# Decoder layer on one core: a table of urgencies in the planner, and the last expert's sums, layer norm and store of batch 1 in two halves

## The edit

First, `schedule()` breaks ties by way to the end plus a number from a new table `EARLY`: a positive number in it makes a task more urgent, a negative one less. It acts only between stages that can begin at the same time. The table has 62 entries, for tasks of all parts of the kernel.

Second, the last expert of batch 1 is no `F2` task but two `FL` tasks of 256 tokens (two tiles of 128) each: eight matmuls, then two sums. Its layer norm and store are the tasks `LE` and `OE`, one for each half. In `LE` the root of variance plus epsilon is taken on ScalarE and the reciprocal on VectorE, where GpSimd took a power before. `RO` runs one root on a single column after the last silu. Batch 0's end stays as it was.

```diff
           "MT": (1, 1), "OT": (1, 1), "ONT": (1, 1), "OP": (1, 1), "XT": (1, -1), "CQ": (2, 1), "LG": (1, 1),
-          "RT": (1, 2), "XS": (1, 2), "F2": (1, 1)},
+          "RT": (1, 2), "XS": (1, 2), "F2": (1, 1), "FL": (1, 1)},
     "A": {"A": (1, 1), "F1": (1, 1), "R1": (1, 2), "R3": (1, 1)},
...
             [(1, ("F1", (f,)))] + ([(1, (("F2", (f // 2 - 2,)), 0))] if f >= 4 else []))
-        if f % 2:
+        if f % 2 and f < FT - 1:
             add("F2", (f // 2,), [("PE", 1.76), ("DVE", 0.95)], [("F3", (f,)), ("W2", ())], [(1, ("GATE", (1,)))])
-    for b in range(B):
-        add("LN", (2, b), [("DVE", 1.2), ("POOL", 1.3)], [("F2", (E - 1,)) if b else ("YC", ())])
-        add("LNX", (2, b), [("DVE", 1.05)], [("LN", (2, b))])
-        add("OUT", (b,), [("SP", 0.6)], [("LNX", (2, b))], after=2.0)
+    add("LN", (2, 0), [("DVE", 1.2), ("POOL", 1.3)], [("YC", ())])
+    add("LNX", (2, 0), [("DVE", 1.05)], [("LN", (2, 0))])
+    add("OUT", (), [("SP", 0.6)], [("LNX", (2, 0))], after=2.0)
+
+    add("RO", (), [("ACT", 1.5)], [(("F1", (FT - 1,)), 1), (("R1", (NT - 1,)), 1)])
+    for h in range(2):
+        add("FL", (h,), [("PE", 0.95), ("DVE", 0.55)], [("F3", (FT - 2,)), ("F3", (FT - 1,)), ("W2", ()), ("F2", (E - 2,))])
+        add("LE", (h,), [("DVE", 0.65), ("ACT", 0.25), ("DVE", 0.75)], [("FL", (h,)), ("RO", ())])
+        add("OE", (h,), [("SP", 0.6)], [("LE", (h,))], after=2.0)
     return table
...
                 begin = max([begin] + [ends[k] + LATENCY[engine[k]] for k in held])
-            score = (begin, -way[key])
+            score = (begin, -way[key] - early(item))
             if best is None or score < best[0]:
...
 
+EARLY = {
+    ('A', 11): -36, ('A', 14): -9, ('A', 3): 80, ('A', 5): -7, ('A', 8): 65, ('A', 9): -52, ('B', 0): -26, ('B', 10): 139,
+    ('B', 11): 8, ('B', 12): 6, ('B', 5): 107, ('CV',): -8, ('F1', 1): -10, ('F1', 14): -29, ('F2', 0): -16, ('F2', 4): -9,
+    ('F3', 1): -3, ('F3', 9): -15, ('LN', 2, 0): -44, ('MP', 9): 13, ('MT', 1): -63, ('MT', 2): 28, ('MT', 4): -30,
+    ('MT', 9): -75, ('ONT', 0, 1): -45, ('OP', 0, 0): -52, ('OP', 0, 1): 67, ('OP', 1, 1): -73, ('OT', 7): -57,
+    ('PV', 1): -25, ('PV', 12): -48, ('PV', 15): -62, ('PV', 2): -26, ('PV', 4): 12, ('R1', 10): -72, ('R1', 12): -12,
+    ('R1', 13): 22, ('R1', 3): -2, ('R1', 4): -18, ('R1', 5): -23, ('R1', 7): -4, ('R2', 11): 3, ('R2', 12): -39,
+    ('R2', 14): 39, ('R2', 9): -34, ('R3', 12): 14, ('R3', 14): -12, ('R3', 4): -36, ('R3', 5): 9, ('R3', 8): -9,
+    ('SC', 2): -4, ('SC', 3): -10, ('SK', 0, 3): -10, ('SK', 1, 0): -23, ('SQ', 0, 0, 1): -42, ('SQ', 0, 0, 2): 11,
+    ('SQ', 0, 1, 0): -24, ('SQ', 1, 0, 0): -27, ('U', 1, 'k'): -28, ('U', 1, 'v'): -42, ('VH', 0): 27, ('XS', 3): -75,
+}
+
+
+def early(item):
+    kind, args = item
+    return EARLY.get((kind,) + (args[:1] if kind in ("A", "B", "PV", "MK") else args), 0.0)
+
 SEND = 1.2
...
         tile_u = sb("tile_u", [1, 16], U32)
-        sb("unused", [128, 232])
+        stats_e = sb("stats_e", [128, QT, 6])
+        mv_e = sb("mv_e", [128, QT, 2])
+        rstd_e = sb("rstd_e", [128, QT])
+        root = sb("root", [128, 1])
+        sb("unused", [128, 195])
 
...
                 elif kind == "OUT":
-                    b, = args
-                    sp.wait_ge(s_x, 4 + b + 1)
-                    sp.dma_start(out_d[b].rearrange("(i p) d -> p i d", p=128), x_tok[:, b, :, :]).then_inc(s_out, 16)
-            sp.wait_ge(s_out, 16 * B)
+                    sp.wait_ge(s_x, 5)
+                    sp.dma_start(out_d[0].rearrange("(i p) d -> p i d", p=128), x_tok[:, 0, :, :]).then_inc(s_out, 16)
+                elif kind == "OE":
+                    h, = args
+                    sp.wait_ge(s_xe, h + 1)
+                    sp.dma_start(out_d[1].rearrange("(i p) d -> p i d", p=128)[:, 2 * h:2 * h + 2, :],
+                                 x_tok[:, 1, 2 * h:2 * h + 2, :]).then_inc(s_out, 16)
+            sp.wait_ge(s_out, 16 * 3)
 
...
                     last.then_inc(j_full, 1)
+                elif kind == "FL":
+                    h, = args
+                    ps = bank(JOB[item])
+                    fill_done(pe, "B", [("F3", (FT - 2,)), ("F3", (FT - 1,))])
+                    for i in (2 * h, 2 * h + 1):
+                        for f in (FT - 2, FT - 1):
+                            last = nc.tensor.matmul(ps[:, 128 * i:128 * i + 128], hid[:, f % 4, 128 * i:128 * i + 128],
+                                                    w2[:, 128 * f:128 * f + 128], start=f == FT - 2, stop=f == FT - 1)
+                    last.then_inc(j_full, 1)
                 elif kind == "RT":
...
                     nc.scalar.activation(silu[:, f % 2, :], psA[a % SIZE["A"]][:, :], ACT.Silu).then_inc(a_done[a % SIZE["A"]], 1)
+                elif kind == "RO":
+
+                    nc.scalar.activation(root[:, :], c32[:, C_ONE + 1:C_ONE + 2], ACT.Sqrt)
+                elif kind == "LE":
+                    h, = args
+                    act.wait_ge(s_mve, h + 1)
+                    nc.scalar.activation(rstd_e[:, 2 * h:2 * h + 2], mv_e[:, 2 * h:2 * h + 2, 1], ACT.Sqrt,
+                                         bias=c32[:, C_ONE + 1:C_ONE + 2]).then_inc(s_sqe, 1)
                 elif kind == "XS":
...
                     for i in range(QT):
-                        last = nc.vector.bn_stats(stats[:, i, :], (z if args != (2, 1) else z2)[:, i, :])
+                        last = nc.vector.bn_stats(stats[:, i, :], z[:, i, :])
                     link(last)
...
                     for i in range(QT):
-                        last = nc.vector.tensor_scalar(x_tok[:, b, i, :], (z if n < 5 else z2)[:, i, :], mv[:, i, 0:1], rstd[:, i:i + 1], ALU.subtract, ALU.mult)
+                        last = nc.vector.tensor_scalar(x_tok[:, b, i, :], z[:, i, :], mv[:, i, 0:1], rstd[:, i:i + 1], ALU.subtract, ALU.mult)
                     last.then_inc(s_x, 1)
...
 
-                    if not marked:
+                    if item not in marked:
                         marked.append(item)
...
                     nc.vector.tensor_tensor(hid[:, f % 4, :], psB[h % SIZE["B"]][:, :], silu[:, f % 2, :], ALU.mult).then_inc(b_done[h % SIZE["B"]], 1)
+                elif kind == "FL":
+                    h, = args
+                    ps = bank(JOB[item])
+                    for i in (2 * h, 2 * h + 1):
+                        ins = nc.vector.scalar_tensor_tensor(out=z2[:, i, :], in0=ps[:, 128 * i:128 * i + 128], scalar=gw[:, 0, i, E - 1:E],
+                                                             in1=z2[:, i, :], op0=ALU.mult, op1=ALU.add)
+                    free(JOB[item], ins)
+                    job_free(dve, JOB[item])
+                elif kind == "LE":
+                    h, = args
+                    tiles = (2 * h, 2 * h + 1)
+                    if item not in marked:
+                        marked.append(item)
+                        for i in tiles:
+                            last = nc.vector.bn_stats(stats_e[:, i, :], z2[:, i, :])
+                        link(last)
+                        for i in tiles:
+                            last = nc.vector.bn_aggr(mv_e[:, i, :], stats_e[:, i, :])
+                        last.then_inc(s_mve, 1)
+                        continue
+                    dve.wait_ge(s_sqe, h + 1)
+                    link(nc.vector.reciprocal(rstd_e[:, 2 * h:2 * h + 2], rstd_e[:, 2 * h:2 * h + 2]))
+                    for i in tiles:
+                        last = nc.vector.tensor_scalar(x_tok[:, 1, i, :], z2[:, i, :], mv_e[:, i, 0:1], rstd_e[:, i:i + 1], ALU.subtract, ALU.mult)
+                    last.then_inc(s_xe, 1)
                 elif kind == "F2":
...
     c32[:, C_ONE] = (p % 32 >= ROWS) & (p % 32 < KR)
+    c32[:, C_ONE + 1] = EPS
 
```

More of the change, by code:

```diff
@@ L610, in layer_kernel @@
         s_yg = sem("s_yg")
+        s_mve = sem("s_mve")
+        s_sqe = sem("s_sqe")
+        s_xe = sem("s_xe")
         s_out = sem("s_out")
```

## What the kernel has to compute

```python
x = _layernorm(x + _L0_attn_ref(x, ...))
x = _layernorm(x + _L0_xattn_ref(x, ctx_1024, ctx_1024, ...))
x = _layernorm(x + _L0_ffn_ref(x, ...))
...
def _layernorm(x, axis=-1, eps=1e-05):
    m = jnp.mean(x, axis=axis, keepdims=True)
    v = jnp.var(x, axis=axis, keepdims=True)
    return (x - m) / jnp.sqrt(v + eps)
...
# the experts
h1 = jnp.einsum('th,eih->tei', x, w1)
h3 = jnp.einsum('th,eih->tei', x, w3)
y = jnp.einsum('tei,ehi->teh', jax.nn.silu(h1) * h3, w2)
out = jnp.einsum('te,teh->th', expert_w, y)
```

## Baseline

| what | before |
|---|---|
| device time, median of 3 runs (lowest to highest) | 267.58 us (266.43 to 268.08) |
| the profiled execution: its time | 266.47 us |
| its span in the profile | 264.7 us |
| TensorE matmul busy | 233.1 us (88%), 1385 matmuls |
| VectorE busy | 184.0 us (69%), 614 instructions |
| ScalarE busy | 156.9 us (59%), 311 instructions |
| GpSimd busy | 95.4 us (36%), 153 instructions |
| mean granted TensorE clock | 0.987 of full speed |
| DMA | 12.57 MB, mean 47 GB/s |

### Profiler output for the unedited kernel

One profiled execution on the slowest core, in us unless ns is written; L12 is line 12 of the kernel. 1 busy time (PEld: TensorE's weight loads), 2 busy tenths in 40 slices (PEclk: granted clock), 3 DMA queues, 4 the chain that ended last, 5 costly groups with the idle time before them and its releaser, 6 DMA issues. The chain is left out here.

```text
span 264.7 us, 4496 instructions
## 1 busy us (share of the span) xinstructions
PE 233.1 (88%) x1385; PEld 160.1 (60%) x1385; DVE 184.0 (69%) x614; ACT 156.9 (59%) x311; POOL 95.4 (36%) x153
## 2 busy tenths in 40 slices
PE   7677999989998989999998966979799999999960
PEld 3254775666674656666654344554389788897850
DVE  6558878884999886765955569993177873679543
ACT  1669576786789956875887642547466755221300
POOL 9983292174413355241744511065000102711001
PEclk9979999999999999999999999999999999999997
DMA  6970000001000400000031200001411121101001
GB/s 240 340 264 1 2 0 1 2 29 53 2 0 0 158 2 1 4 0 0 5 115 41 83 0 1 0 30 52 120 30 32 31 62 40 50 22 40 1 1 42
DMA packets 10552, 12.57 MB, mean 47 GB/s; under 512 B 1184, under 2 KB 7712, under 8 KB 10400
## 3 DMA queue, kind: packets, MB, share of 16 engines
q1 hardware_dynamic: 9440, 10.43, 12.1%
q0 software_dynamic: 512, 1.05, 1.3%
q10 hardware_dynamic: 576, 0.79, 0.8%
HBM read 9.25 MB, written 3.01 MB: 46 GB/s over the span
## 5 line engine op out<-in xcount | busy, mean ns | idle before, releaser
L1450 DVE CUSTOM_DVE_ANT_0 junk<-psA,c 128x128 bf16<-128x128 f32 (+3 forms) x128 | 56.0, 487 | 14.2 <-PE psA L969 13.6
L1244 ACT ACTIVATE prob<-psB 128x512 f32<-128x512 f32 (+1 forms) x88 | 47.1, 559 | 13.2 <-PE psB L998 12.5
L969 PE MATMUL psA<-kst,qa 128*128 128x512 f32 (+1 forms) x88 | 37.7, 441 | 3.7 <-DVE negm L1450 1.8
L998 PE MATMUL psB<-qb,kst 128*128 128x512 f32 (+3 forms) x128 | 38.6, 346 | 2.5 <-ACT prob L1244 1.0
L998 PEld LDWEIGHTS psB<-qb,kst 128*128 128x128 f32 x128 | 22.8, 188 | 17.8 <-issue 8.5
L1455 DVE TENSOR_REDUCE negm<-psA 128x3 f32<-128x462 f32 (+1 forms) x48 | 26.3, 578 | 10.1 <-PE psA L969 10.0
L1244 ACT ACTIVATE prob_more<-psB 128x512 f32<-128x512 f32 (+1 forms) x48 | 24.5, 528 | 10.8 <-PE psB L998 10.2
L821 POOL TENSOR_SCALAR_AFFINE_SELECT prob<-prob 128x256 f32<-128x256 f32 x32 | 13.1, 408 | 45.6 <-ACT prob_more L1244 45.5
L969 PEld LDWEIGHTS psA<-kst,qa 128*128 128x128 f32 x88 | 16.9, 194 | 11.8 <-issue 6.9
L853 POOL TENSOR_SCALAR mv<-mv 128x4 f32<-128x4 f32 x6 | 1.4, 228 | 61.2 <-DVE mv L1487 61.0
L1286 ACT ACTIVATE silu<-psA 128x512 f32<-128x512 f32 x16 | 9.6, 598 | 22.5 <-PE psA L875 21.2
(11 more groups left out here) (180 smaller groups left out, 536.0 us busy)
## 6 DMA issues: line engine op xcount, KB each, us to landing
c<-w_dram SPq DMA_DIRECT2D x8, 256.0 KB, 2.7
w<-w_dram SPq DMA_DIRECT2D x1, 1024.0 KB, 4.7
xs_dram<-kst SPq DMA_DIRECT2D x1, 960.0 KB, 7.1
ys_dram<-ys SPq DMA_DIRECT2D x7, 128.0 KB, 1.8
rest<-xs_dram SPq DMA_DIRECT2D x3, 256.0 KB, 3.4
c<-c_dram SPq DMA_DIRECT2D x1, 666.0 KB, 8.6
xT<-xt_dram SPq DMA_DIRECT2D x2, 256.0 KB, 4.8
x_tok<-x_dram SPq DMA_DIRECT2D x1, 512.0 KB, 10.4
```

Of the source, the lines that this page charges most:

```text
L969: last = nc.tensor.matmul(ps[:, c:c + heads * width].rearrange("p (n w) -> p n w", n=heads), qa[:, u % SLOTS, 128 * i:128 * i + 128], keys ...
L998: last = nc.tensor.matmul(ps[:, c:c + S - 128 * kt], keys, qb[:, u % 2, 128 * kt:S], start=m == 0, stop=m == len(blocks) - 1, skip_group_c ...
L1244: nc.scalar.activation(dst, psB[n % SIZE["B"]][:, 0:cols], ACT.Exp, scale=SCALE).then_inc(b_done[n % SIZE["B"]], 1)
L1450: last = nc.vector.tensor_tensor_reduce(out=junk[:, p, cols], in0=psA[p][:, cols], in1=c32[:, C_MASK + S - width:C_MASK + S], scale=-1.0, ...
```

## Expected

The prediction saw different bounds in different stretches, with TensorE busy 88% of the span and an unoverlapped chain at the end. It summed 267.6 - 2.1 (end) - 1.8 (order) = 263.7 us, range 260.3 to 267.0.

## On the chip

Faster: a run takes 3.4% less time than it did.

| what | before | after |
|---|---|---|
| device time, median of 4 runs each (lowest to highest) | 267.25 us (266.43 to 268.08) | 258.46 us (256.72 to 258.93) |
| ratio after to before | | 0.9659 (0.9604 to 0.9714) |
| the profiled execution: time, span | 266.47, 264.7 us | 258.49, 256.7 us |
| TensorE busy | 233.1 us (88%) | 233.5 us (91%) |
| TensorE idle in the span | 31.6 us | 23.2 us |

The change is 3.4% faster. It has the same 1385 matmuls. In the totals their busy time is the same to 0.4 us, and the gain stands as idle time of TensorE.

The account below looks back on a forecast made before the run.

Parts of the forecast that it names:

- The direction: Whole kernel: faster by over 1% with chance 0.68, within 1% with 0.23, slower by over 1% with 0.09.
- What the order could bring: Whole kernel: the other order can only bring back waits of TensorE, put at 1.8 us with much doubt.
- the full stretches between: TensorE outside the first 30 us and 150 to 180: these stretches give nothing to the other order.
- the waits in the first 30 us: Start of the kernel: TensorE is idle 7.5 us there, mostly behind loads.
- Counting idle time alone: TensorE's idle time, 7.5 us in the first 30 and 5.9 between 150 and 180, taken as the order's source.
- The shorter end: End of the kernel: two overlapping halves and the root on ScalarE take 2.1 us off.
- 7.7 us for the old chain up to the store: End of the kernel before: the last 7.7 us before the output leaves are one chain without any overlap.
- The scaling: End of the last layer norm: scaling done at 260.0 instead of 262.02, 2.0 us earlier.
- the overlap: Last expert and layer norm in halves: second half's statistics done by 258.45; first half's reciprocal and scaling (0.7) fit only partly.
- The store: Last output store: may land 0.1 to 0.2 us sooner with half the bytes.
- The root on ScalarE costs nothing: End of the kernel: ScalarE has nothing to do after its last silu, so the root's table load is hidden.
- The way to the other side: Attention stretches: order starves VectorE or ScalarE, costs 4 us, eats the end's 2 us: 269.5 us; over 1% slower 0.09.

## Review

### Why the prediction was wrong

The main cause of the outcome is the other order. With the table put into the kernel before and nothing else changed, the time fell from 268.47 to 261.38 us, ratio 0.9736; with the new end alone (the last expert's sums, layer norm and store in two halves, the root on ScalarE) and the old order kept, it fell to 265.83 us, ratio 0.9911. The change as a whole took 258.46 us, which is below the predicted range of 260.3 to 267.0; it was forecast at 263.7. The direction was right, with a chance of 0.68 on faster by over 1%.

- **What the order could bring: wrong, and this is the step that failed.** The prediction said that the order can only bring back waits of TensorE, counted those in the first 30 us and between 150 and 180, held that the full stretches between give nothing, and put 1.8 us on it. It brought 7.1, so this term of the sum was about a quarter of what it measured. The stretches from 30 to 120 us, at 28.3 to 29.1 us busy of 30, were not full: they gave back 3 us by themselves (idle 4.06 to 1.11 us). In all, the same 837 matmuls were done at 150 us instead of 157. In the stretches that the prediction did count, the first 30 us gave 1.2 us of idle time (7.5 to 6.3), and 1.9 of the 5.9 us of idle time between 150 and 180 came back unchanged: 7 us with 29 matmuls, 5.06 us busy in both. It also took the waits in the first 30 us for loads mostly; the trace of before names none there that a load ended, but VectorE, ScalarE and GpSimd. With the table in force only for the planner's choices up to 150 us the kernel took 261.60 us, ratio 0.9741; only for later ones, 264.68 us, ratio 0.9844. So the larger part comes from the choices up to 150 us, where attention runs and batch 0's router hasn't begun.
- **Counting idle time alone.** The prediction took TensorE's idle time for all that an order can bring back. Of the 7.0 us won up to there, 4.65 are idle time and 2.35 are recorded busy time of the same matmuls (141.64 to 139.29 us). Matmuls recorded with 0.39 to 0.40 us start 0.23 to 0.24 us apart in a full stretch, so short pauses can hide in busy time; that the 2.35 us are such waiting is argued, not shown.
- **The shorter end: nearly right in size, right in mechanism only in part.** Forecast were 2.1 us from two overlapping halves and a root on ScalarE; the trace shows 1.75 (9.8 to 8.0 us from the last matmuls to the end), and the new end alone with the old order measured 2.4 us (1.5 to 3.3). The prediction's 7.7 us for the old chain up to the store don't fit its rows, which give 7.1; its sum went by the rows. The scaling was to end 2.0 us sooner and ended 1.34 sooner: the chain from the last expert's first matmul to the last scaling went from 7.09 us (254.93 to 262.02) to 5.75 (248.68 to 254.43). VectorE is one queue, and the second half's statistics wait behind the first half's reciprocal and scaling. So the overlap, for which the forecast had a net 0.6 us (statistics done at 258.45 instead of 259.43, less 0.4 for the first half's scaling), gained nothing up to the last aggregates (4.59 us, 4.50 before), and that is what the scaling missed. The gain came from the root and reciprocal off GpSimd (0.56 us where 1.48 were) and from a last scaling of two tiles (0.60 us where 1.11 were). The store landed 0.4 us sooner where 0.1 to 0.2 were forecast (from 2.7 us after the scaling to 2.3), with half the bytes last.
- **The root on ScalarE costs nothing: right.** Its table load took 1.28 us at 247.80, while ScalarE had nothing else to do.
- **The way to the other side.** The prediction's strongest rival was an order that starves VectorE or ScalarE in the attention stretches and costs 4 us there. It did not come with this table, but a slower order is close by: with one of the 62 entries left out the kernel took 272.25 us, ratio 1.0135. And with the new end but an empty table, the new tasks' own effect on the greedy choices cost about what the shorter end gives (267.98 us, ratio 0.9986).

What stays open is which single choices in the first 150 us carry the gain. The runs show that one small entry can overturn them, not that any one brings a known share.

### What to carry to other kernels

When instructions are issued in a fixed order by a greedy planner, don't take a stretch at 94 to 97% busy for full: many small waits over a long program, here none longer than 1.8 us, added up to more than the plain chain at the end, and another answer to the planner's ties brought them back with no instruction changed. Compare a planner's forecasts with a few measured orders before choosing by it; here its ratios held to 0.4% over six orders, so it ranked them as the chip did. An edit of the task list reorders everything: the shorter chain with the order that the planner then chose by itself gained nothing. To compare two orders in a profile, look for windows with the same counts of instructions on every engine rather than for the same times.

### What the runs showed of the hardware

The granted clock of TensorE fell in the profiled execution of the change to 0.50, the level of 1.2 GHz, from 159 to 163 us, with 0.66 in the 2 us before and 0.64 in the 2 after. What went before it, in the change's 7 us from 150.00, was 29 matmuls with 5.06 us busy; in the kernel before the same 29 matmuls with 5.06 us busy, from 157.00, were followed by full speed. So the same work before it had either outcome. Windows of the change:

```profile
157.00:159.00 2.00, 1.60 (x7) 1.53 (x8) 1.97 (x6) 0.60 (x1) 0.00 (x0) 0.66 0.00 0
159.00:163.00 4.00, 4.00 (x18) 3.75 (x17) 2.15 (x18) 1.25 (x3) 0.00 (x0) 0.50 0.00 0
```

The profile before is the exception among the eight profiled executions: its clock was 1.00 between 150 and 190 us, and in the other seven, the one with the old order and the new end included, the mean there was 0.83 to 0.91.

The Trainium skill ("TensorE: Matmul & The Clock Gate", section "What's actually happening") says that the clock has two levels, 1.2 and 2.4 GHz, set by how busy the engine has been recently; by the 0.50 and 1.00 in the windows, the trace agrees on the levels.

A switch of ScalarE from silu to the root cost 1.31 us, from the end of the silu at 247.79 to the start of the root at 249.10, nearly all of it the 1.28 us load. The Trainium skill ("ScalarE: Activation LUTs", section "What ACT_TABLE_LOAD costs") gives 1283 ns for the load, and 2.66 us for a switch with its drain. The trace agrees on the load; it shows no such drain between the two instructions, with nothing else queued on ScalarE behind the last silu, and here the measured 1.31 us stand.
